# Graph attention layer: target terms as a transposed product column, one more round per graph, row maxima on GpSimd

### Which function is being tuned?

```python
B, N, D = 32, 256, 256
def graph_attention(x, adj, W, a_src, a_dst):
    Wh = jnp.einsum('bnd,de->bne', x, W)
    e_src = jnp.einsum('bnd,d->bn', Wh, a_src)
    e_dst = jnp.einsum('bnd,d->bn', Wh, a_dst)
    logits = e_src[:, :, None] + e_dst[:, None, :]
    logits = jnp.where(logits >= 0, logits, 0.2 * logits)
    logits = jnp.where((adj == 0)[None], -jnp.inf, logits)
    attn = jnp.nan_to_num(jax.nn.softmax(logits, axis=-1), nan=0.0)
    return jnp.einsum('bnm,bmd->bnd', attn, Wh)
...
x = layernorm(x + message_passing(x, adj, ...))
x = layernorm(x + multi_head_attention_1(x, adj, ...))
x = layernorm(x + graph_attention(x, adj, ...))
x = layernorm(x + multi_head_attention_3(x, adj, ...))
```

### What does the change do?

The six replicated-vector products of a graph are gone. The `a_dst` column is one more column of the `Wh` product; ScalarE copies both term columns (`e_ends`), and TensorE turns the target column, read as a broadcast 128x128 operand, into equal rows by two transposes. The masked maximum, the source sum and the weighted sum of a graph move to a later place in the rounds. The weighted sum is split into two halves around the new transposes. The row maxima (add, leaky slope, negation) move from three VectorE instructions to four on GpSimd. The opening steps of the last layer follow one round later on the compute engines. The diff, without renamed declarations:

```diff
-OPENED_AFTER = {(0, B - 1): [-2], (0, B): [-1], (1, B - 1): [-2], (1, B): [-1], (2, B - 1): [-2], (2, B): [-1]}
+OPENED_AFTER = {(0, B - 1): [-2], (0, B): [-1], (1, B - 1): [-2], (1, B): [-1], (2, B): [-2], (2, B + 1): [-1]}
 ALL_STORED_BEFORE = [0, 1, 2, 1]
-TRANSFERS_OPENED_AFTER = {**OPENED_AFTER, (2, B): [], (2, B + 1): [-1]}
+TRANSFERS_OPENED_AFTER = {**OPENED_AFTER, (2, B - 1): [-2], (2, B): [], (2, B + 1): [-1]}
...
-            columns.append((w2[HIGH][:, dt, D:WE], w2[LOW][:, dt, D:WE], va[:, dt:dt + 1], WE - D))
-            columns.append((dst_rep[HIGH][:, dt, :], dst_rep[LOW][:, dt, :], va[:, 2 + dt:3 + dt], P))
+            for end in range(2):
+                column = slice(D + end, D + end + 1)
+                columns.append((w2[HIGH][:, dt, column], w2[LOW][:, dt, column],
+                                va[:, 2 * end + dt:2 * end + dt + 1], 1))
 
         def prep_gpsimd(pool):
...
             def __init__(self, L):
-                super().__init__(L, ["dst_ps", "max_ready", "wh_ps", "e_src_ready", "wh_ready", "src_max",
-                                     "row_max", "neg_max_ready", "summed", "logits_ready", "exp_ready",
+                super().__init__(L, ["dst_ps", "max_ready", "wh_ps", "e_ends_ready", "wh_ready", "row_max",
+                                     "summed", "logits_ready", "exp_ready",
                                      "pt_ps", "pt_ready", "recip_raw", "recip_ready",
                                      "neg_mean_ready", "shift_ready"])
...
             def gpsimd(self, pool):
+                S = self.s
+
+                def row_max(g):
+
+                    pool.wait_ge(S["max_ready"], g.count(1, 1))
+                    pool.wait_ge(S["e_ends_ready"], g.count(1, 1))
+                    wait(pool, S["row_max"], g.count(4))
+                    part(pool)
+                    nc.gpsimd.tensor_tensor(node_max[:, 0, :], maxes[:, g.par, 0:NT], e_ends[:, g.par, :, 0], ALU.add
+                                            ).then_inc(S["row_max"], 1)
+                    pool.wait_ge(S["row_max"], g.count(4, 1))
+                    wait(pool, S["exp_ready"], g.count())
+                    part(pool)
+                    nc.gpsimd.tensor_scalar(node_max[:, 1, :], node_max[:, 0, :], 0.0, -1.0, ALU.max, ALU.mult
+                                            ).then_inc(S["row_max"], 1)
+                    nc.gpsimd.tensor_scalar(node_max[:, 3, :], node_max[:, 0, :], 0.0, -NEG_SLOPE, ALU.min, ALU.mult
+                                            ).then_inc(S["row_max"], 1)
+                    pool.wait_ge(S["row_max"], g.count(4, 3))
+                    nc.gpsimd.tensor_tensor(node_max[:, 2, :], node_max[:, 1, :], node_max[:, 3, :], ALU.add
+                                            ).then_inc(S["row_max"], 1)
+
                 def step(g):
+                    if g.has(0):
+                        row_max(g)
                     if g.has(-2):
                         self.pool_rstd(pool, g + -2)
                         self.pool_shift(pool, g + -2)
...
 
-                    pe.wait_ge(S["xt_high"], g.count(1, 1))
-                    pe.wait_ge(S["xt_low"], g.count(1, 1))
+                    pe.wait_ge(S["e_ends_ready"], g.count(1, 1))
                     if g.is_number(0):
                         pe.wait_ge(layers[1].s["o_ready"], B)
                     wait(pe, S["max_ready"], g.count())
-                    three_pass(ps[:, 1, 0:N],
-                               [([dst_rep[p][:, kt, :] for p in (0, 1)], [self.xt(g)[p][:, kt, :] for p in (0, 1)])
-                                for kt in range(DT)]).then_inc(S["dst_ps"], 1)
+                    for mt in range(NT):
+                        last = nc.tensor.transpose(ps[:, 1, mt * P:(mt + 1) * P],
+                                                   e_ends[:, g.par, mt, 1:2].to_broadcast([P, P]), ident[:])
+                    last.then_inc(S["dst_ps"], 1)
 
                 def wh(g):
 
...
                         pe.wait_ge(layers[1].s["pt_odd"], H // 2 * B)
+                    pe.wait_ge(S["xt_high"], g.count(1, 1))
+                    pe.wait_ge(S["xt_low"], g.count(1, 1))
                     wait(pe, S["wh_ready"], g.count())
+                    wait(pe, S["e_ends_ready"], g.count())
                     for nt in range(NT):
                         last = three_pass(ps[:, 2 + nt, 0:WE],
...
 
-                def weighted_sum(g):
-                    if g.is_number(B - 2) or g.is_number(B - 1):
-                        busy(14, 5)
-                    pe.wait_ge(S["pt_ready"], g.count(1, 1))
-                    pe.wait_ge(S["wh_ready"], g.count(1, 1))
-                    wait(pe, S["y_summed"], g.count(1, -1))
-                    for nt in range(NT):
-                        for mt in range(NT):
-                            last = nc.tensor.matmul(ps[:, 6 + g.par, nt * D:(nt + 1) * D],
-                                                    probs_t[:, 0, mt * N + nt * P:mt * N + (nt + 1) * P],
-                                                    v_sb[:, g.par, mt, :], start=(mt == 0), stop=(mt == NT - 1))
-                    last.then_inc(S["y_ps"], 1)
+                def weighted_sum(g, nt):
+                    if nt == 0:
+                        if g.is_number(B - 2) or g.is_number(B - 1):
+                            busy(14, 5)
+                        pe.wait_ge(S["pt_ready"], g.count(1, 1))
+                        pe.wait_ge(S["wh_ready"], g.count(1, 1))
+                        wait(pe, S["y_summed"], g.count(1, -1))
+                    for mt in range(NT):
+                        last = nc.tensor.matmul(ps[:, 6 + g.par, nt * D:(nt + 1) * D],
+                                                probs_t[:, 0, mt * N + nt * P:mt * N + (nt + 1) * P],
+                                                v_sb[:, g.par, mt, :], start=(mt == 0), stop=(mt == NT - 1))
+                    if nt == NT - 1:
+                        last.then_inc(S["y_ps"], 1)
 
                 def step(g):
+                    if g.has(-2):
+                        weighted_sum(g + -2, 0)
+                    if g.has(0):
+                        dst_rows(g)
+                    if g.has(-2):
+                        weighted_sum(g + -2, 1)
                     if g.has(-1):
                         transpose_probs(g + -1)
                     if g.has(2):
                         self.pe_transpose_x(pe, g + 2)
                     if g.has(1):
-                        dst_rows(g + 1)
                         wh(g + 1)
-                    if g.has(-1):
-                        weighted_sum(g + -1)
                 return step
 
             def scalar(self, act):
...
 
-                def e_src_copy(g):
+                def e_ends_copy(g):
                     act.wait_ge(S["wh_ps"], g.count(1, 1))
-                    wait(act, S["src_max"], g.count(1, -1))
-                    nc.scalar.activation(e_src[:, g.par, :], ps[:, 2:4, D], ACT.Copy
-                                         ).then_inc(S["e_src_ready"], 1)
+                    wait(act, S["row_max"], g.count(4, -7))
+                    wait(act, S["dst_ps"], g.count(1, -1))
+                    wait(act, S["summed"], g.count(1, -1))
+                    nc.scalar.activation(e_ends[:, g.par], ps[:, 2:4, D:WE], ACT.Copy
+                                         ).then_inc(S["e_ends_ready"], 1)
 
                 def source_sum(g):
 
-                    act.wait_ge(S["e_src_ready"], g.count(1, 1))
+                    act.wait_ge(S["e_ends_ready"], g.count(1, 1))
                     act.wait_ge(S["max_ready"], g.count(1, 1))
                     if g.is_number(0):
                         act.wait_ge(layers[1].s["pt_ps"], H * B)
                     wait(act, S["logits_ready"], g.count())
                     for nt in range(NT):
                         last = nc.scalar.activation(probs[:, 1, nt, :], probs[:, 0, nt, :], ACT.Identity,
-                                                    bias=e_src[:, g.par, nt:nt + 1])
+                                                    bias=e_ends[:, g.par, nt, 0:1])
                     last.then_inc(S["summed"], 1)
 
                 def exps(g):
                     act.wait_ge(S["logits_ready"], g.count(1, 1))
-                    act.wait_ge(S["neg_max_ready"], g.count(1, 1))
+                    act.wait_ge(S["row_max"], g.count(4, 4))
                     if g.is_number(0):
                         act.wait_ge(layers[1].s["recip_ready"], B)
                     wait(act, S["recip_raw"], g.count(1, -1))
@@ -1224,15 +1257,15 @@
                 def step(g):
                     if g.has(0):
                         wh_copy(g)
+                        source_sum(g)
                     if g.has(2):
                         self.act_xt_high(act, g + 2, S["wh_ps"])
+                    if g.has(1):
+                        e_ends_copy(g + 1)
                     if g.has(0):
                         exps(g)
```

(45 more changed lines are left out.)

### What did one profiled run look like?

One profiled execution on the slowest core, in us unless ns is written; L12 is line 12 of the kernel. 1 busy time (PEld: TensorE's weight loads), 2 busy tenths in 40 slices (PEclk: granted clock), 3 DMA queues, 4 the chain that ended last, 5 costly groups with the idle time before them and its releaser, 6 DMA issues.

```text
span 1327.1 us, 42751 instructions
## 1 busy us (share of the span) xinstructions
PE 1286.9 (97%) x13008; PEld 1105.6 (83%) x13008; DVE 1046.4 (79%) x3847; ACT 1059.9 (80%) x3187; POOL 824.6 (62%) x1162
## 2 busy tenths in 40 slices
PE   7999989999999999999899999899999999999996
PEld 6888888888888888888689888788888888888885
DVE  5788867887878787878678998578788878787886
ACT  3444459989898999899768787689998898889985
POOL 3455645777777777777523333467777777777775
PEclk9999999999999999999999999999999999999999
DMA  5233310110100011000022222100011001100100
GB/s 151 97 115 117 103 73 24 40 37 32 40 36 35 32 40 39 32 32 34 33 97 103 103 101 89 49 34 34 34 40 40 32 32 40 40 32 32 40 26 33
DMA packets 50749, 71.90 MB, mean 54 GB/s; under 512 B 6000, under 2 KB 26096, under 8 KB 50672
## 3 DMA queue, kind: packets, MB, share of 16 engines
q1 hardware_dynamic: 50672, 70.93, 15.0%
HBM read 12.20 MB, written 8.39 MB: 16 GB/s over the span
## 4 chain that ended last, share of the span: by engine, by line
PE 83%; DVE 8%; issue 4%; ACT 2%; POOL 1%; DMA 1%; DVEq 1%; SPq 0%; POOLq 0%; ACTq 0%
PE ps L245 38%; PE ps L783 19%; PE ps L800 9%; PE ps L763 9%; PE ps L413 3%; PE ps L819 2%; PE ps L1166 2%; DVE stats L444 1%; DVE probs L1248 1%; DVE probs_t L1259 1%; DVE probs_t L1305 1%; ACT probs L918 1%; DMA x_in<-x_res 1%; DMA x_res<-in_L_gnn_Wo 0%; DVE mean_var L452 0%
## 5 line engine op out<-in xcount | busy, mean ns | idle before, releaser
L918 ACT ACTIVATE probs<-probs,neg_max 128x256 f32<-128x256 f32 x1024 | 510.2, 502 | 48.1 <-DVE neg_max L998 45.2
L998 DVE CUSTOM_DVE_ANT_0 probs<-ps,mask 128x256 f32<-128x256 f32 x1024 | 385.1, 419 | 156.8 <-PE ps L763 155.6
L783 PE MATMUL ps<-ident,probs 128*128 128x128 f32 x2048 | 322.4, 280 | 9.3 <-ACT probs L918 4.9
L783 PEld LDWEIGHTS ps<-ident,probs 128*128 128x128 f32 x2048 | 224.3, 140 | 82.0 <-DVE probs_t L1008 36.2
L459 POOL TENSOR_SCALAR var_eps<-mean_var 128x2 f32<-128x2 f32 x128 | 24.7, 193 | 277.0 <-DVE mean_var L452 277.0
L918 ACT ACTIVATION_READ_ACCUMULATOR probs<-probs,neg_max 128x1 f32 x1024 | 195.5, 191 | 0.0
L1008 DVE COPY probs_t<-ps 128x512 f32<-128x512 f32 x256 | 176.4, 689 | 23.1 <-PE ps L783 22.8
L928 ACT ACTIVATE probs_t<-ps 128x512 f32<-128x512 f32 x256 | 150.8, 589 | 35.1 <-PE ps L783 35.1
L471 POOL TENSOR_SCALAR y_out<-y_sb,mean_var,rstd 128x256 f32<-128x256 f32 x124 | 151.8, 1228 | 0.5 <-POOL rstd L463 0.5
L800 PE MATMUL ps<-probs_t,v_sb 128*32 128x256 f32 x2048 | 137.0, 385 | 1.3 <-ACT probs_t L928 1.3
L675 POOL TENSOR_SCALAR recip_rep<-recip,defined 128x256 f32<-128x256 f32 x128 | 59.7, 477 | 110.9 <-DVE recip L1013 110.9
(11 more groups left out here) (193 smaller groups left out, 3833.0 us busy)
## 6 DMA issues: line engine op xcount, KB each, us to landing
x_res<-y_out SPq DMA_DIRECT2D x96, 256.0 KB, 2.3
x_in<-x_res SPq DMA_DIRECT2D x96, 256.0 KB, 2.3
x_in<-in_x SPq DMA_DIRECT2D x32, 256.0 KB, 2.8
out_y<-y_out SPq DMA_DIRECT2D x32, 256.0 KB, 2.1
x_res<-in_L_gnn_W SPq DMA_DIRECT2D x3, 256.0 KB, 4.6
x_res<-in_L_gnn_Wq SPq DMA_DIRECT2D x2, 256.0 KB, 4.7
x_res<-in_L_gnn_Wk SPq DMA_DIRECT2D x2, 256.0 KB, 5.0
x_res<-in_L_gnn_Wv SPq DMA_DIRECT2D x2, 256.0 KB, 5.2
```

Of the source, the lines that this page charges most:

```text
L783: last = nc.tensor.transpose(ps[:, bank, kt * N + qt * P:kt * N + (qt + 1) * P], probs[:, h, qt, kt * P:(kt + 1) * P], ident[:])
L918: last = nc.scalar.activation(probs[:, h, qt, :], probs[:, h, qt, :], ACT.Exp, bias=neg_max[:, g.par, j:j + 1], scale=-1.0, accum_out=sums ...
L998: last = nc.vector.tensor_tensor_reduce(probs[:, h, qt, :], ps[:, BANK_S + h % HG, qt * N:(qt + 1) * N], mask[:, qt, :], -SCALE, HIGHEST, ...
```

### How fast was the old version?

| | before |
|---|---|
| time, median of 3 | 1330.05 us (1329.84 to 1331.29) |
| profiled execution | 1329.33 us, its span 1327.1 us |
| busy in the whole span | PE 1286.9, DVE 1046.4, ACT 1059.9, POOL 824.6 us |
| in 40 us of graph attention (from 720 to 760 us) | PE 38.79, DVE 36.18, ACT 32.16, POOL 12.67 us |
| granted TensorE clock there | 1.00 |

### Faster or slower?

New time over old: 1.0089, so slower.

The changed kernel takes 1342.38 us (median of 4, 1340.61 to 1342.57) beside 1329.94 us for the kernel before, a ratio of 1.0089 with a 95% interval of 1.0071 to 1.0106. It is slower, by 0.9%; the predicted 1333.5 us and the range up to 1340 us were too low. The profiled execution took 1340.61 us, its span is 1338.8 us.

The account below looks back on a forecast made before the run. VectorE was taken to pace the graph attention rounds: -0.36 + 0.48 + 0.05, or 0.17 us a written-out round, about 0.1 less in loop rounds, some +2.5 us over 32 rounds, +1 us at layer joints: 1333.5 us, between 1326 and 1340 us.

Parts of the forecast that it names:

- That VectorE, not TensorE, sets the round: Graph attention rounds: VectorE sets the pace, idle only some 0.2 us of 4.86 us; TensorE's freed 0.5 us doesn't count.
- The saving of 0.36 us a round: VectorE sheds three small row-maximum instructions: 0.22 us for the first, 0.07 us for each other, 0.36 us a round.
- The new wait for ScalarE's sum: Leaky slope on VectorE can start 1.83 us after the masked maximum began, instead of 1.35 us: a 0.48 us wait.
- the forecast of "slower": Whole kernel: a time slower than before by more than 0.2%, chance 0.5.
- a round of 4.98 us, made of 4.86 us and 0.12 us, with less added in the loop: VectorE's written-out round of 4.86 us, less 0.36 us, plus 0.48 us wait; loop rounds win back about 0.1 us.
- GpSimd, counted with 0.05 us a round: Row maxima on GpSimd behind power operation and shift: exponentials start later, may push ScalarE's next sum, +0.05 us a round.
- The strongest way to the other side, 1318.5 us with the sum hidden: ScalarE's sum hides behind VectorE's other work; 0.36 us kept for 32 rounds, 11.5 us; chance of faster 0.25.
- The joints of the layers: Where the layers meet, the first masked maximum starts a round later: +1 us.

### Why was the prediction wrong in size?

**The main cause.** The time rose by 12.4 us, 9.7 of them in the graph attention's rounds. The change moves VectorE's masked maximum so that two waits open in its queue in every round, and VectorE sets the pace. (1) The leaky slope now comes right behind the masked maximum of the same graph and waits for ScalarE's sum in between, 0.35 to 0.45 us a round; that sum in turn starts only when the maximum has ended (0.08 us after it), so the two stand in series. With the residual sum (0.79 us) put ahead of the slope, this wait was gone and the kernel took 1334.3 instead of 1342.4 us. (2) The masked maximum now follows a short instruction with its three semaphore waits and an increment right before it, and VectorE stands idle while its queue works through them. With only these waits moved to a place beside a longer instruction, the kernel took 1336.3 us.

Over two rounds of the loop the account closes. Before, they took 10.25 us (701.21 to 711.46 us); after, 10.92 us (716.08 to 727.00 us), 0.67 us more. The wait for the sum adds 1.80 + 1.90 us from maximum to slope, less 2 x 1.35 us of work, 1.00 us. From the start of the aggregation to the next VectorE instruction it is 0.46 + 0.77 us instead of 0.16 + 0.51 us, 0.56 us more. The three small instructions save 2 x 0.36 us, and 0.18 us of issue time before the residual sum (0.40 us in the kernel before in one of the two rounds, 0.22 us in the other) is gone too. 1.00 + 0.56 - 0.72 - 0.18 = 0.66 us.

**That VectorE, not TensorE, sets the round: right.** TensorE's work fell from 38.79 to 34.27 us in a 40 us stretch, and the time rose. In the kernel before, the list of waits of the loop (690 to 800 us) has none of VectorE for another engine: 4.1 us for its own statistics and 4.7 us of issue.

**The saving of 0.36 us a round: right for the loop, too large for written-out rounds. The new wait for ScalarE's sum: right.** In written-out rounds the three small instructions took 0.24 us, not 0.36 us (0.10 us from the first to the next, 688.35 to 688.45 us, where the loop has 0.22 us). The forecast was 1.83 us from the maximum to the slope; 1.80 and 1.90 us were measured. This wait is one half of why the forecast of "slower" came true; the other half, the longer gap ahead of the masked maximum, was not in it.

**The step that failed: a round of 4.98 us, made of 4.86 us and 0.12 us, with less added in the loop.** The sum counted only the wait for ScalarE's sum against the saving and put the place ahead of the masked maximum at nothing: it took the maximum to follow the aggregation as closely as the first row-maximum instruction had (0.16 us), and the issue time of the loop to be hidden by long instructions. Only the part before the residual sum was hidden. The part before the masked maximum grew, to 0.32 us in written-out rounds and to 0.46 and 0.77 us in the loop. Its starting point was misread as well: the 4.86 us from 701.21 to 706.07 us are a round of the loop, in which 4.86 and 5.39 us alternate; written-out rounds took 4.75 us (slopes at 684.56 and 689.31 us). So a written-out round grew by 0.37 us, to 5.12 us (683.83 to 688.95 us), where 0.17 us was forecast, and a loop round by 0.33 us, where 0.07 us was. Some +2.5 us were forecast for the rounds (the terms themselves, for 10 written-out and 22 loop rounds, give 3.2 us); from the first to the last leaky slope it was 163.6 - 153.9 = 9.7 us.

**GpSimd, counted with 0.05 us a round: right for the changed kernel, too small as a limit.** In the changed kernel the power operation starts 0.34 us after the normalization whose buffer it reuses has ended. One more GpSimd instruction in each round's row maxima, about 0.4 us with its wait, cost 2.9 us in all. But once one of VectorE's two waits is removed, a ring through GpSimd holds the rounds at 5.1 us: power operation, shift, row maxima, exponentials, normalization, next power operation. It was without slack with either wait removed, so neither gain of 6 and 8 us shows the whole of what its wait cost, and with both removed the kernel stayed at 1336.2 us; with both removed and the maxima back on VectorE it took 1323.1 us. So taking the three instructions off VectorE bought nothing: put back alone, with the rest as changed, the time was 1338.5 us, no longer than with them on GpSimd.

**The strongest way to the other side, 1318.5 us with the sum hidden: not reached by that alone.** With the residual sum put ahead of the slope, ScalarE's source sum was hidden, and the time was 1334.3 us. For less, it took the masked maximum's waits moved earlier and the row maxima back on VectorE as well, and then it was 1323.1 us, with 4.84 us a round both in VectorE's queue and in a ring of ScalarE and TensorE.

**The joints of the layers: twice the forecast.** +1 us was forecast; the first slope comes 1.1 us later and the part behind the last one is 0.9 us longer, 2.0 us together.

**GpSimd beside VectorE.** The second row-maximum instruction of GpSimd took 0.23 us at its shortest and 0.52 to 0.68 us where VectorE's slope ran beside it, and it ended 0.10 us after the slope did (slope 723.55 to 724.24 us, GpSimd 723.66 to 724.34 us). The Trainium skill, "SBUF — State Buffer", section "Who interferes with whom", says that a VectorE instruction with two SBUF inputs contends with a GpSimd instruction that reads SBUF; by that rule, the trace agrees, since both inputs of the slope are in SBUF. The Trainium skill, "Perfetto Trace Analysis", section "Optimizing Scalar/DVE Operations", warns that moving operations between these two engines might not help, since they share a read port; the times with the maxima back on VectorE agree, 1338.5 against 1342.4 us and 1323.1 against 1336.2 us. How much of that is the shared port no run shows by itself: of the ring of 5.10 us with the residual sum first, the drawn-out instruction is 0.33 us (0.53 us for 0.20 us).

**What stays open.** With the maxima put back alone the medians differ by 3.9 us. The loop accounts for 1.7 us of it (10.75 us for 10.90 us in two rounds, eleven times); where the rest lies is not settled, and the first rounds of that profiled execution took 1.3 us longer, which no run explains. In the fastest kernel VectorE's queue and the ring of ScalarE and TensorE are equally full, and which of them sets the pace was not tried. The transposes in place of the six products, and the extra round, were not undone by themselves; nothing measured here says what each is worth alone.

### What carries over to other kernels?

Before work is taken off the engine that sets the pace, lay out its queue as it will be: for each instruction, what the one before it is and whether its result comes back from another engine in time; here a new wait of 0.5 us and a gap longer by 0.3 us a round ate a saving of 0.36 to 0.54 us. Put semaphore waits that are long satisfied beside a long instruction, not behind a short one. And follow each buffer that is reused round the engines: instructions moved to an idle engine may stand in a ring (here GpSimd and ScalarE, 5.1 us) that is then longer than the round one hopes for.

### What did the runs show of the hardware?

Three waits whose values come from the loop counter and an increment, behind VectorE's two short aggregations (0.25 us together), cost 0.29 to 0.33 us (0.46 to 0.17 us, and 0.77 to 0.44 us with the loop's end between), and 0.15 us in written-out rounds, where the values are constants (0.32 to 0.17 us). Beside the statistics (0.75 us) they cost nothing that the trace shows. With one of the three waits gone, the gap was 0.14 to 0.15 us shorter in the loop and 0.08 us shorter in written-out rounds (0.24 us, 691.57 to 691.81 us). A GpSimd instruction on 128x2 elements was drawn out from 0.23 to 0.68 us by a VectorE instruction of 0.69 us that ran beside it.
